# Routing logits from rows not yet normalised, quadrant products in a linear attention, and a projection with its first two blocks interleaved

**Profiler page.** One profiled execution on the slowest core, in us unless ns is written; L12 is line 12 of the kernel. 1 busy time (PEld: TensorE's weight loads), 2 busy tenths in 40 slices (PEclk: granted clock), 3 DMA queues, 4 the chain that ended last, 5 costly groups with the idle time before them and its releaser, 6 DMA issues.

```text
span 1065.9 us, 9957 instructions
## 1 busy us (share of the span) xinstructions
PE 1006.1 (94%) x3388; PEld 542.7 (51%) x3388; DVE 362.1 (34%) x1008; ACT 201.7 (19%) x415; POOL 319.5 (30%) x247
## 2 busy tenths in 40 slices
PE   6999999999999999999958999989999999994997
PEld 4555555555555435544445566544444555453332
DVE  6044372156000147701233100171120265576214
ACT  3132321111111038800011111121110020012220
POOL 2888887888888800000000000010000000001210
PEclk9999999999999999999978999999999999995999
DMA  9655545544544630022166898663433115553997
GB/s 334 173 99 145 143 106 140 138 100 90 145 102 99 202 123 2 1 79 79 64 212 197 301 347 325 242 244 100 158 101 110 44 59 208 207 178 121 404 362 258
DMA packets 63852, 174.32 MB, mean 164 GB/s; under 512 B 22224, under 2 KB 22960, under 8 KB 63680
## 3 DMA queue, kind: packets, MB, share of 16 engines
q1 hardware_dynamic: 38800, 146.56, 40.3%
q0 software_dynamic: 20960, 15.63, 8.1%
q10 hardware_dynamic: 4048, 11.59, 3.0%
HBM read 161.79 MB, written 11.95 MB: 163 GB/s over the span
## 4 chain that ended last, share of the span: by engine, by line
PE 46%; POOL 24%; DMA 12%; issue 10%; DVE 6%; ACT 2%; SPq 0%; ACTq 0%; DVEq 0%; POOLq 0%
PE bank L1024 12%; PE bank L1000 10%; POOL n_lo L536 7%; POOL n_hi L536 7%; PE bank L1220 6%; POOL w_lo L536 5%; POOL w_hi L536 4%; PE bank L1013 4%; DMA G<-in_stream 3%; PE bank L1245 2%; PE bank L1112 2%; DMA Y<-in_stream 2%; PE bank L1374 1%; DMA n_hi<-count,ridx 1%; DMA Y<-xs,idx 1%
## 5 line engine op out<-in xcount | busy, mean ns | idle before, releaser
L1013 PE MATMUL bank<-xnT,ring 128*128 128x384 f32 x896 | 291.8, 486 | 1.8 <-ACT xnT L693 1.2
L1013 PEld LDWEIGHTS bank<-xnT,ring 128*128 128x128 f32 x896 | 170.1, 190 | 120.4 <-ACT xnT L693 1.5
L590 POOL DMA_INDIRECT Y<-xs,idx x10 | 10.5, 1046 | 527.6 <-DVE idx L1806 443.4
L536 POOL DMA_INDIRECT n_lo<-count,ridx x48 | 83.2, 1734 | 15.0 <-issue 14.1
L536 POOL DMA_INDIRECT n_hi<-count,ridx x48 | 80.2, 1672 | 16.4 <-issue 14.0
L1024 PE MATMUL bank<-ring,Y 128*128 128x512 f32 x192 | 83.6, 594 | 0.0
L1024 PE MATMUL bank<-ring,xnT 128*128 128x512 f32 x192 | 82.7, 592 | 0.0
L1013 PE MATMUL bank<-Y,ring 128*128 x256 | 82.7, 486 | 0.0
L1220 PE MATMUL bank<-ring,Y 128*128 128x352 f32 x256 | 78.7, 466 | 0.7 <-issue 0.7
L717 ACT ACTIVATE Y<-bank,sbias,scale 128x384 f32 (+1 forms) x48 | 32.2, 671 | 202.3 <-PE bank L1013 184.4
L1000 PE MATMUL bank<-ring,Y 128*128 128x512 f32 x160 | 70.0, 593 | 0.0
(11 more groups left out here) (305 smaller groups left out, 1073.2 us busy)
## 6 DMA issues: line engine op xcount, KB each, us to landing
ring<-in_stream SPq DMA_DIRECT2D x144, 512.0 KB
ring<-in_up SPq DMA_DIRECT2D x32, 704.0 KB, 5.9
Y<-in_stream SPq DMA_DIRECT2D x18, 512.0 KB, 6.6
G<-in_stream SPq DMA_DIRECT2D x16, 512.0 KB, 7.2
ring<-in_dn SPq DMA_DIRECT2D x7, 1024.0 KB, 5.8
rows<-keys SPq DMA_DIRECT2D x10, 512.0 KB
ys<-Y ACTq DMA_DIRECT2D x9, 512.0 KB, 7.6
xnT<-in_stream SPq DMA_DIRECT2D x6, 512.0 KB
```

What stands on the lines that cost most here:

```text
L536: pool.indirect_dma_start(table, bass.IndirectOffsetOnAxis(ap=at[:, e:e + 1], axis=0), what[:, e:e + 1], None, **how).then_inc(done, 16)
L590: pool.indirect_dma_start(dst, None, src, bass.IndirectOffsetOnAxis(ap=idx[:, col:col + 1], axis=0))\
L1013: last = pe.matmul(bank[to][:, 0:N], ring[:, r, k * P:(k + 1) * P], rhs(k), start=(k == 0), stop=(k == KB - 1))
```

**Old kernel.**

| what | value |
|---|---|
| time, median of 3 (lowest to highest) | 1070.32 us (1067.17 to 1071.71) |
| the profiled execution's own time, its span | 1067.81 us, 1065.9 us |
| TensorE busy | 1006.1 us, 94% |
| VectorE busy | 362.1 us, 34% |
| ScalarE busy | 201.7 us, 19% |
| GpSimd busy | 319.5 us, 30% |
| mean granted TensorE clock | 0.974 of full speed |
| moved by DMA | 174.32 MB, mean 164 GB/s |

**Task.**

```python
# layer 0, experts: top 2 of 8
hidden = layernorm(x)                      # after both attention branches
mixed = hidden @ wqkv.T                    # 384 x 24: q, k, v of 8 each
attn = softmax(q[..., :, None] * k[..., None, :], axis=-1)
logits = einsum('bsej,bsj->bse', attn, v)
top_logits, idx = top_k(logits, 2)
# layer 1, linear attention (16 heads of 64)
Q, K = sigmoid(xn @ W_Q), sigmoid(xn @ W_K);  V = xn @ W_V
KV = einsum('bnhk,bnhv->bhkv', K, V)
num = einsum('bnhk,bhkv->bnhv', Q, KV)
den = einsum('bnhk,bhk->bnh', Q, K.sum(axis=1))[..., None] + 1e-8
out = (num / den).reshape(B, N, H * DV) @ W_fc
x = x + gat(xn) + layernorm(out + xn) * gamma + beta
# layer 1, experts: top 1 of 8
feats = layernorm(x)
eid = argmax(feats @ centroids.T, axis=1)
xhat = layernorm_of(feats)                 # normalised once more
y = feats + relu((xhat * g[e] + b[e]) @ w1[e] + b1[e]) @ w2[e] + b2[e]
alpha = sigmoid(feats @ centroids[e])
out = alpha * y + (1 - alpha) * feats
```

**Change tried.**

- **Logits from raw rows.** In both layers the blocks are turned before they are normalised, half a block at a time, and multiplied by the router's weights as they are. The column sums of these weights (one matmul with ones) correct for the mean: layer 0 uses raw * rstd - sums * mean * rstd, layer 1, where only the order matters, raw - sums * mean. Layer 0's choice is made for blocks 0 and 1 ahead of block 2.
- **Quadrant products.** Each of the two 128 x 128 products of a pair of heads becomes two of 64 x 64, one for each head; the denominator's use the two quadrants off the diagonal, so each of the four has its own quadrant of TensorE. VectorE's last step per pair becomes two of 64 partitions.
- **Interleaved projection.** Of layer 1's last projection, five slots of blocks 0 and 1 are taken before block 0's fourth.
- **First pair without a gather.** Layer 1's first pair of experts takes its rows by one-hot matmuls from the normalised rows in SBUF, already turned; the other pairs are still gathered. The load of w2 of the second pair waits for these matmuls and the second pair's gather.
- Dummy matmuls (`keep_busy`, fp16, 384 columns, into a free bank) are added after the logits, between the steps of ranking and listing and, in layer 0, after the first gathered rows are turned. Some waits are split in halves.

```diff
-EW, GL, G2, ZE, EL, AF = range(1, 7)
-MIXED, ALBC, AFF = range(1, 4)
+EW, GL, GM, G2, ZE, EL, AF = range(1, 8)
+SUMS, MIXED, MIXED2, ALBC, CSUM, AFF, AFF2 = range(1, 8)
...
+        small_sums = w[:, 824:848]
+        cent_sums, aff_sums = [spw[:].rearrange("p a b -> p (a b)")[:, i:i + NE] for i in (0, NE)]
+        first_pair = Y[:, 1, 2432:2432 + N].rearrange("p (b n) -> p b n", b=NB)
...
-            sp.wait_ge(M1s.gathered, 16)
+            sp.wait_ge(M1s.xt_ready, 2)
             sp.wait_ge(odd_gathered, 16)
...
+            def pairs():
+
+                pool.wait_ge(R1.rows_known, 1)
+                pool.wait_ge(xs_stored, 96)
+                for i in range(1, PAIRS):
+                    if i > 2:
+                        pool.wait_ge(M1s.xt_ready, 2 * i - 2)
+                    gather(Xgs[i % 2], xs, i, odd_gathered if i % 2 else M1s.gathered)
...
+            for b in range(NB - 1):
+                seed(1 + b, b, b + 1)
                 evict_block(TP0, b)
-
-
+                store_normed(b)
             act.wait_ge(act_input, GL)
-            act.activation(w[:, 200:392], w[:, 200:392], ACT.Exp).then_inc(act_output, 1)
+            act.activation(w[:, 200:328], w[:, 200:328], ACT.Exp).then_inc(act_output, 1)
+            evict_half(TP0, NB - 1, 0)
+            seed(NB, NB - 1, NB)
+            evict_half(TP0, NB - 1, 1)
+            act.wait_ge(act_input, GM)
+            act.activation(w[:, 328:392], w[:, 328:392], ACT.Exp).then_inc(act_output, 1)
+            store_normed(NB - 1)
...
+            def keep_busy(n, to):
+                for _ in range(n):
+                    pe.matmul(bank[to][:, 0:N], id16, iota, start=True, stop=True)
...
+            def turn_raw(half, b):
+
+                pe.wait_ge(x1_done, half * NB + b + 1)
+                pe.wait_ge(t_evicted, T_LN2 + 2 * b + half - 1)
+                for k in range(4):
+                    last = pe.transpose(bank[half][:, k * P:(k + 1) * P],
+                                        xr[:, b, (4 * half + k) * P:(4 * half + k + 1) * P], ident)
+                last.then_inc(tp_ready, 1)
+
+            def raw_logits(b, half):
+
+                pe.wait_ge(t_evicted, T_LN2 + 2 * b + half + 1)
+                to = bank[2][:, b * 24:(b + 1) * 24] if b < NB - 1 else bank[5][:, 0:24]
+                for k in range(4 * half, 4 * half + 4):
+                    last = pe.matmul(to, xtok(k, b), wqkv[:, k, :], start=(k == 0), stop=(k == KB - 1))
+                if half and b:
+                    last.then_inc(pe_output, 1)
+
+            gnn_slots = range(4, 8)
             arrived = 16 * (CH_O // 8 + 2)
             pe.wait_ge(biases_and_gates_in, 64)
-            for b in range(NB):
-                block_rows(b, mix_slots, tok(2), arrived, True, False)
-                if b:
-                    turn_block(T_LN2, NB, b - 1)
+            block_rows(0, range(0, 4), tok(2), arrived, True, False)
+            block_rows(0, gnn_slots, tok(4), arrived, False, True)
+            for b in range(1, NB):
+                block_rows(b, range(0, 2), tok(2), arrived, True, False)
+                for half in range(2):
+                    turn_raw(half, b - 1)
+                if b == 1:
+                    pe.matmul(bank[5][:, 24:48], ones, small_sums, start=True, stop=True).then_inc(pe_output, 1)
+                block_rows(b, range(2, 4), tok(2), arrived, False, False)
+                for half in range(2):
+                    raw_logits(b - 1, half)
                 block_rows(b, gnn_slots, tok(4), arrived, False, True)
-                if b:
-                    if b == 1:
-                        pe.wait_ge(x1_done, NB)
-                    logits(T_LN2, wqkv, 3 * NE, b - 1)
-            turn_block(T_LN2, NB, NB - 1)
-            logits(T_LN2, wqkv, 3 * NE, NB - 1)
+            turn_raw(0, NB - 1)
+            turn_raw(1, NB - 1)
+            raw_logits(NB - 1, 0)
+            keep_busy(1, 6)
+            raw_logits(NB - 1, 1)
+            keep_busy(26, 6)
...
-            def list_rows(R, turns, of):
-
+            def list_rows(R, turns, of, spare):
+
+                keep_busy(3, spare)
                 for e in range(turns):
+                    if e:
+                        keep_busy(1, spare)
...
-                pe.wait_ge(S.xt_done, 2 * v + 2)
                 for j in range(4):
+                    if j % 2 == 0:
+                        pe.wait_ge(S.xt_done, 2 * v + j // 2 + 1)
...
-                for to, what in ((5 + 2 * (a % 2), ksbd), (4 + 2 * (a % 2), kvbd)):
-                    last = pe.matmul(bank[to][:, 0:N], what[:, a, :], YT(1)[:, a, :], start=True, stop=True)
+                lower, upper = slice(0, DH), slice(DH, P)
+                for to, what, own, other in ((4 + 2 * (a % 2), kvbd, lower, lower), (4 + 2 * (a % 2), kvbd, upper, upper),
+                                             (5 + 2 * (a % 2), ksbd, lower, upper), (5 + 2 * (a % 2), ksbd, upper, lower)):
+                    last = pe.matmul(bank[to][other, 0:N], what[own, a, other], YT(1)[own, a, :], start=True, stop=True,
+                                     skip_group_check=True)
...
+            def fc_rows(b, slots):
+                for r in slots:
+                    if b == 0:
+                        pe.wait_ge(landed[r], arr(4)(r))
+                        if r < 4:
+                            pe.wait_ge(product_taken, PR_NUM + 2 * r + 2)
                     for k in range(2):
-                        last = pe.matmul(bank[2 + 3 * half][:], attended(2 * (r % 4) + k), ring[:, r, k * 512:(k + 1) * 512],
-                                         start=(r % 4 == 0 and k == 0), stop=(r % 4 == 3 and k == 1))
-                last.then_inc(block_done, 1)
+                        last = pe.matmul(bank[2 + r // 4 * 3 + b][:], tok(2)(2 * (r % 4) + k, b), ring[:, r, k * 512:(k + 1) * 512],
+                                         start=(r % 4 == 0 and k == 0), stop=(r % 4 == 3 and k == 1),
+                                         skip_group_check=True)
+                    if r % 4 == 3:
+                        last.then_inc(block_done, 1)
 
             def fc_block(b, half):
                 block_rows(b, range(4 * half, 4 * half + 4), tok(2), 0, True, True, half)
 
+            fc_rows(0, range(0, 3))
+            fc_rows(1, range(0, 2))
+            fc_rows(0, range(3, 8))
+            fc_rows(1, range(2, 8))
+
+            def turn_features(half, b):
+
+                pe.wait_ge(x2_done, 2 * NB + 2 * b + half + 1)
+                pe.wait_ge(t_evicted, T_FE + 2 * b + half - 1)
+                for k in range(4):
+                    last = pe.transpose(bank[half][:, k * P:(k + 1) * P],
+                                        xr[:, b, (4 * half + k) * P:(4 * half + k + 1) * P], ident)
+                last.then_inc(tp_ready, 1)
+
+            def affinities(b, half):
+
+                pe.wait_ge(t_evicted, T_FE + 2 * b + half + 1)
+                to = bank[2][:, b * NE:(b + 1) * NE] if b < NB - 1 else bank[5][:, 0:NE]
+                for k in range(4 * half, 4 * half + 4):
+                    last = pe.matmul(to, xtok(k, b), cent[:, k, :], start=(k == 0), stop=(k == KB - 1))
+                if half and b:
+                    last.then_inc(pe_output, 1)
+
+            pe.wait_ge(zf_done, 2)
+            pe.matmul(bank[5][:, NE:2 * NE], ones, cent_sums, start=True, stop=True).then_inc(pe_output, 1)
             for half in range(2):
-                fc_first_block(half)
+                turn_features(half, 0)
+            fc_block(2, 0)
             for half in range(2):
-                fc_block(1, half)
-            turn_block(T_FE, 3 * NB, 0)
-            fc_block(2, 0)
-            pe.wait_ge(zf_done, 2)
-            logits(T_FE, cent, NE, 0)
+                affinities(0, half)
             fc_block(2, 1)
-            for b in range(1, NB):
-                turn_block(T_FE, 3 * NB, b)
-                logits(T_FE, cent, NE, b)
+            for half in range(2):
+                turn_features(half, 1)
+            for half in range(2):
+                affinities(1, half)
+            keep_busy(6, 3)
+            for half in range(2):
+                turn_features(half, 2)
+            for half in range(2):
+                affinities(2, half)
+            keep_busy(10, 7)
             rank_rows(R1)
+            keep_busy(8, 7)
+
             def pair_slots(b, i):
                 return hslot[:, b, 2 * i:2 * i + 2, :].rearrange("p e n -> p (e n)")
 
-            list_rows(R1, PAIRS, pair_slots)
-            for n in range(DIRECT):
+            def select_first_pair(half):
+
+                for k in range(4):
+                    for b in range(NB):
+                        last = pe.matmul(bank[pair_banks(0)[half]][:, k * P:(k + 1) * P],
+                                         YN(3)[:, b, (4 * half + k) * P:(4 * half + k + 1) * P], first_pair[:, b, :],
+                                         start=(b == 0), stop=(b == NB - 1))
```

(215 more changed lines are left out.)

119 lines of the change are left out of this document (36 added, 83 removed).

**After the run.** Run time went down by 1.6%.

The changed kernel took 1051.84 us (median of 4, 1050.82 to 1053.08), the kernel before 1068.74 us on the same chip: a ratio of 0.9841, with a 95% interval of 0.9809 to 0.9874. The profiled execution has a span of 1049.0 us against 1065.9, 16.9 us less.

A forecast was written before the change was run, and what follows sets the result against it. Bounds: GpSimd's edge tables until about 390 us, then, where the change acts, TensorE with short VectorE chains, and weight transfers at the very end. Terms 8 + 3 + 1 + 5 = 17 us gave 1053 us, range 1044 to 1061.

The forecast's parts named there:

- layer 0's routing: Layer 0, last projection's end to choice of experts: 16.2 us shrink to about 9, plus about 1 us from clock; 8 us.
- products in quadrants: Layer 1's linear attention: head-pair products of 1.30 us halve if four quadrants run side by side, nothing if two; counted 3 us.
- the interleaved projection: Layer 1's last projection: interleaving hides VectorE's last divisions, about 1 us.
- the routing of layer 1: Layer 1, projection's end to experts: some 9 us cut, but transfers move earlier only by the second pair's gather, 4 to 5 us.
- a shorter way to the choice of experts: Layer 0: turning and logits start on raw half blocks beside the statistics, two blocks' choice already made; 7 us go.
- a warmer TensorE: Layer 0's routing: TensorE kept warm, about 1 us more.
- the first term: Layer 0's routing: 7 us from the shorter chain to the choice and about 1 us from a warm TensorE, 8 us.
- The limit named: Layer 1's end: DMA full from about 1000 us, so the end follows transfers, moved only by the second pair's gather.
- The rival that would have left it at 1068 us: Both layers: quadrants gain nothing, dummies delay ranks, early choice delays block 2, transfers start no earlier; within half a per cent 0.05.

**Why the prediction was right.**

Forecast were 1053 us, 17 us less, in four terms: 8 us from layer 0's routing, 3 from products in quadrants, 1 from the interleaved projection, 5 from the routing of layer 1, capped by the weight transfers. Measured were 1051.84 against 1068.74 us, and a span 16.9 us shorter. The main cause is that the chain of waits between the last projection and the experts got shorter in both layers. In layer 0 the first gather was issued 13.0 us after the projection's end instead of 18.2. In layer 1 the last stretch of weight transfers, which fills DMA to the end, was issued 22.1 us after it instead of 26.5, and most of that hangs on the dummy matmuls that keep TensorE's granted clock up. By the marks of the two traces, layer 0 gave 8.1 us, layer 1's attention with its projection 3.8, and its routing 4.9.

**Layer 0, 8 us forecast, 8.2 measured, but made up otherwise.** With layer 0's part alone the kernel took 1060.35 us against 1068.57. The forecast was 7 us from a shorter way to the choice of experts and 1 us from a warmer TensorE. The choice did end 7.0 us earlier (550.17 against 557.21 us), 9.6 us after the projection's end where about 9 were forecast. But three things that I had not counted changed what came of it.

- The logits of block 1, 1.7 us of TensorE, moved from behind block 2's matmuls to ahead of their end, so that of the 2.5 us of lead at this projection's start only 0.5 us were left at its end.
- The first gather no longer waited for the row numbers (552.04 us) but for the store of the last normalised block (issued 546.31, landed 552.84 us). Measured from the projection's end the gather came 5.2 us earlier in the profile of the changed kernel, and 3.3 to 4.0 us in those of five kernels with the same logits and store in layer 0. The last store had been as slow before (8.4 us), but landed unseen behind the row numbers. A chain that is cut short hands the end to its neighbour.
- In return came the new order of the first attention scores, which I had left out of the sum although the diff holds it. A stall of 2.80 us for ScalarE's eviction went, and the next projection began 2.5 us earlier; with the old order put back it began 1.9 us later again. The first up-projection took 9.56 us instead of 11.25, at a granted clock of 0.76 instead of 0.50 from 557 to 566 us, and a wait of 2.0 us for layer 1's first weights disappeared (0.8 to 1.4 us of it were left in five other kernels with the new layer 0).

The forecast 1 us for a TensorE kept warm in layer 0 was not the dummies' work, as far as one profile without them shows. With all dummies left out the granted clock was 0.75 in that stretch, and from the first gather's issue to the end of the first up-projection passed 16.4 us, against 17.2 with the dummies and 18.3 in the kernel before: the four dummies on the chain, 1.3 us, cost what they gave back or more.

The step that failed is thus the composition of the first term: the errors cancelled, and that the sum came out at 8 was luck.

**Quadrants, 3 us forecast, 2.85 measured to the last product and 2.6 to the end of the projection behind it.** The forecast took the middle between all four tiles side by side and two. The trace shows nearly the first: a pair of heads' products fell from 1.30 to 0.81 us, and the last two pairs from 2.58 to 1.46 us, factors of 0.62 and 0.57 and not 0.5. Each chunk behind a product grew by 0.2 us. The Trainium skill, TensorEngine Tiling (Array Packing), section Overview, has the array split into four independent 64 x 64 tiles; by that, as an estimate, the four products would take 0.65 us, half of 1.30, and the trace comes near it but not to it. With the full products put back the kernel took 1054.37 us instead of 1051.84. VectorE's step in two halves of 64 partitions cost it about 0.55 us more per pair and nothing on the chain.

**Interleaving, 1 us forecast, 1.2 left for it,** as what the stretch from the Q projection's start to the last projection's end gained beyond the quadrants. A wait of 1.13 us of TensorE for VectorE's last division is gone from it. No run took the interleaving back alone.

**Layer 1's routing, 5 us forecast of which the trace shows 4.9.** From the last projection's end to the first expert matmul 28.4 us became 20.4: 8.0 us, where 9 were forecast. But from that end to the last instruction only 4.9 us were gained (109.2 against 104.3). The limit named was that DMA is full and the second pair's gather lets the transfers go. Both held; in the kernel before DMA was full from 985 us on already (0.99 to 1000 us). From the first issue of those transfers to the span's end are 82.7 us before, 82.2 after, and in six kernels with other delays 81.6 to 83.0. And with these transfers and those queued behind them held back until the first pair's up-projection was done, the kernel took 1058.4 us, 6.6 more, although TensorE's first wait for any of them came 17 us after their issue. TensorE's lead of 20.0 us at the first pair shrank to 16.9 at the end for that reason.

What made these transfers start earlier was not what the forecast named. It gave the 9 us, and the 4 to 5 us of them that reach the transfers, to the raw logits and to the first pair's missing gather. With both kept and only the dummies left out, the first expert matmul came 24.1 us after the projection's end (28.4 before, 20.4 with dummies) and the transfers were issued 25.9 us after it (26.5 and 22.1). From that end to the last instruction the kernel then took 108.3 us, 0.9 less than before instead of 4.9. The selection of the first pair's rows by matmuls stands ahead of the second pair's gather, and at the low clock it takes 5.48 us a half instead of 2.94, and begins 14.3 us after the projection's end instead of 13.2: that uses up most of what the missing gather and the raw logits save. So 4.0 of these 4.9 us hang on the dummies, for which the forecast had put nothing in layer 1. The term came out in size, but only in part by its own mechanism.

That SyncE's weights and ScalarE's store meet although two engines issue them is what the Trainium skill says, DMA: Bandwidth & Descriptors, section Issuing engines are not separate DMA queues: both end on the same 16 DMA engines and interleave. The trace agrees: the store of 512 KB took 6.53 and 7.35 us at a DMA share of 0.96 and 0.98 in the two profiles looked at, where the quickest store of a normalised block landed in 2.7 us at a share of 0.48.

**The rival that would have left it at 1068 us** had the dummies hold up the ranks, the quadrants gain nothing and the transfers start no earlier. Without dummies the kernel took 1055.87 us, 4 us more and not less: they keep the granted clock at 1.00 in layer 1's routing (0.59 before, 0.67 without them), where half of the selection of rows by matmuls then costs 2.94 us instead of 5.48. The forecast had 1 us for the clock, in layer 0, and none in layer 1; a quarter of the whole gain hangs on it.

**What to carry to other kernels.**

Before you add up what a shorter chain saves, list what else the next step waits for and when that arrives: here a store of 512 KB and a row of weight transfers each took over as soon as the logits were quicker, and kept 1 to 3 us each. Where DMA is full to the end, find the one semaphore that lets the last stream start and price every change by how much earlier that is; the distance from there to the end hardly moved, whatever TensorE did. Read every hunk of a diff against the waits of its own stretch: a reordering that the title doesn't mention was worth about 2 us. And price dummy matmuls place by place: here they were worth 4 us where other matmuls stood on a chain of short steps in layer 1, and the traces show no gain from them in layer 0.

**What was not expected of the hardware.**

- Four products on the four quadrants of TensorE, each of 64 x 64 with 384 columns of float32, took 0.81 us together, where two at full size take 1.30; in a row of two such groups 0.73 us each. The chunk of eight full-size matmuls behind a group took 5.36 us instead of 5.16.
- Dummy matmuls in the gaps of a chain of short waits raised the granted clock of a 21 us stretch from 0.67 to 1.00. Where four of them stood on the chain, in layer 0, they took 1.3 us. The Trainium skill, TensorE: Matmul & The Clock Gate, Part 1, has the clock follow how busy TensorE has been; the trace agrees in layer 1's routing, with 96 records in 21.0 us at 0.67 without the dummies and 141 in 20.5 us at 1.00 with them. In layer 0, from 557 to 566 us, the clock was 0.75 without and 0.76 with them.
